# A gated recurrence whose spreading and summing products go into tiles of TensorE, with its softmax on ScalarE

### What is the reference?

```python
q = softmax(hidden_states @ Wq)          # over all 256 features
s = softmax(hidden_states @ Wf)
k = 1.0 - s
g = log(s)
v = hidden_states @ Wi
# split into heads of 16; then for each token:
S = S * exp(g)[..., None] + k[..., None] * v[..., None, :]
o = einsum('bhk,bhkv->bhv', q * 16 ** -0.5, S)
return o @ Wo
```

### Which lines change?

The values of a head are reordered in the weights, so that v comes out with features on the partitions (`vt`), in four quarters of 32 partitions. GpSimd takes the differences of v in two operations a group. A spread is now a product with 32 rows from one quarter, and four of them, one for each quarter, fill the four banks of `gla_ps`; they are issued in two halves of two. The contraction is four products into 32 partitions each. The scan adds the increment and then multiplies by `at` (U above), and takes its increments as the first operand. ScalarE normalizes, takes the exponentials from PSUM with the maximum as a bias and the sum as a second output, and divides; VectorE is left with the maximum, the reciprocal, the product of v with the sum of q, and the residual. `repeat`, `weigh`, `gla_after` and the products with `falls` and `nexts` go. The loop over pairs of groups becomes straight code. The output is the same function.

```diff
+GLA_SLOTS = (("z0", "w0"), ("y0",), ("z1", "w1"), ("r0",), (), ("r1",), (), ("r2",), (), ("r3",), (), ("v0",),
+             ("t2", "t0"), ("y1",), ("t3", "t1"), ("v1",))
+GLA_AHEAD = ("z0", "z1", "v0", "v1", "r0", "r1", "r2", "r3", "t2", "t0", "t3", "t1")
+GLA_AFTER = ("y0", "y1")
+GLA_SCALARE = "zvt"
...
-        falls = c.sb(st, "gla_falls", [P, L])
-        nexts = c.sb(st, "gla_nexts", [P, T])
...
+        spreads = c.sb(st, "gla_spreads", [P, 4, P])
+        place = c.sb(st, "gla_place", [P, 4, QUARTER])
+        sums = c.sb(st, "gla_sums", [P, P])
+        less = c.sb(st, "gla_less", [P, B])
...
-        v = c.sb(st, "gla_v", [P, G, D])
-        fall = c.sb(st, "gla_fall", [P, 2, G, D])
-        after = c.sb(st, "gla_after", [P, 2, G, D])
-        wide = c.sb(st, "gla_wide", [P, 4, G, P])
-        weight = c.sb(st, "gla_weight", [P, G, H])
+        low, total = (c.sb(st, f"gla_{n}", [P, G * 2]) for n in ("low", "total"))
+        vt = c.sb(st, "gla_vt", [P, KD, G, L])
+        fall = c.sb(st, "gla_fall", [P, KD, G, L])
...
-        state = c.sb(st, "gla_state", [P, 4, G, L])
-        taken = c.sb(st, "gla_taken", [P, 4, G, T])
-        ot = c.sb(st, "gla_ot", [P, KD, N])
+        state = c.sb(st, "gla_state", [P, QUADS, G, L])
+        taken = c.sb(st, "gla_taken", [P, 2, QUADS, G, T])
+        extra = c.sb(st, "gla_extra", [P, KD, N])
+        ot = c.sb(st, "gla_ot", [P, 2, KD, N])
...
-                    for w in range(nu):
-                        pool.wait_ge(state_ready, nu * g + w + 1)
-                        pool.wait_ge(o_sum, nu * g + w + 1)
-                        pool.tensor_tensor(taken[:, w % 4], state[:, w % 4, :, 1:], qt[:, q, w // DH],
-                                           ALU.mult).then_inc(taken_ready, 1)
...
+                def differences(g, m):
+
+                    pool.wait_ge(px_read, GLA_PX[f"v{m}", g] + 1)
+                    if g:
+                        pool.wait_ge(spread, 2 * (SETS * (g - 1) + 4 * m + 4))
+                    pool.tensor_tensor(fall[:, m, :, 1:], vt[:, m, :, :T], vt[:, m, :, 1:],
+                                       ALU.subtract).then_inc(fallen, 1)
+
+                def take(g, s, q):
+                    n = SETS * g + s
+                    pool.wait_ge(state_ready, QUADS * n + q + 1)
+                    if q == 0 and n >= 2:
+                        pool.wait_ge(o_sum, n - 1)
+                    pool.tensor_tensor(taken[:, s % 2, q], state[:, q, :, 1:], qt[:, g % 2, s // 4],
+                                       ALU.mult).then_inc(taken_ready, 1)
...
+                    elif kind == "v":
+                        for m in range(KD):
+                            last = pe.matmul(bank[:, 0, :N], wv[:, m, k * P:(k + 1) * P], zt[:, m, :],
+                                             start=m == 0, stop=m == KD - 1)
+                    elif kind == "w":
+                        last = pe.matmul(bank[:, 0, :N], sums[:], qt[:, g % 2, k].rearrange("p j t -> p (j t)"),
+                                         start=True, stop=True)
...
+                def increments(g, s, half):
+
+                    n, m, i = SETS * g + s, s // 4, s % 4
+                    if n:
+                        pe.wait_ge(state_ready, QUADS * (n - 1) + 2 * half + 2)
+                    if i == 0 and half == 0:
+                        pe.wait_ge(fallen, KD * g + m + 1)
+                    for q in (2 * half, 2 * half + 1):
+                        at_rows = slice(QUARTER * q, QUARTER * (q + 1))
+                        last = pe.matmul(ps[:, q, :G * L], spreads[at_rows, i, :],
+                                         fall[at_rows, m].rearrange("p j t -> p (j t)"), start=True, stop=True)
                     last.then_inc(spread, 1)
...
-                    pe.wait_ge(taken_ready, r + 5)
-                    if e == 0 and not first:
-                        pe.wait_ge(o_ready, KD * g + m - 1)
-                    pe.matmul(po[:, m, :N], place[:, e, :], taken[:, w % 4].rearrange("p j t -> p (j t)"),
-                              start=e == 0, stop=e == DH - 1).then_inc(o_sum, 1)
-                    if e == 0:
-                        pe.wait_ge(weighed, g + 1)
-                        for j in range(G):
-                            pe.matmul(po[:, m, j * T:(j + 1) * T], after[:T, q, j, m * P:(m + 1) * P],
-                                      c.ident[:T, :T], start=False, stop=False)
...
+                def contract(g, s):
+                    n, m, i = SETS * g + s, s // 4, s % 4
+                    pe.wait_ge(taken_ready, QUADS * (n + 1))
+                    if i == 0 and g:
+                        pe.wait_ge(o_ready, KD * (g - 1) + m + 1)
+                    for q in range(QUADS):
+                        last = pe.matmul(po[QUARTER * q:QUARTER * (q + 1), m, :N], place[:, i, :],
+                                         taken[:, s % 2, q].rearrange("p j t -> p (j t)"), start=i == 0, stop=False)
+                    if i == 3:
+                        pe.wait_ge(py_read, GLA_PY[f"w{m}", g] + 1)
+                        for q in range(QUADS):
+                            last = pe.matmul(po[QUARTER * q:QUARTER * (q + 1), m, :N],
+                                             c.ident[:, QUARTER * q:QUARTER * (q + 1)], extra[:, m, :],
+                                             start=False, stop=True)
+                    last.then_inc(o_sum, 1)
...
+                        if s + 1 < SETS:
+                            increments(g, s + 1, half)
+                        elif g + 1 < NG:
+                            increments(g + 1, 0, half)
+                        if half == 0 and s:
+                            contract(g, s - 1)
+                        elif half == 0 and g:
+                            contract(g - 1, SETS - 1)
+                        for x, of in gla_slot(g, t):
+                            step(x, of)
...
+                def normalize_group(g):
+                    for j in range(G):
+                        b = G * g + j
+                        last = act.activation(z[:T, j, :], c.resid[:T, b, :], ACT.Identity, bias=less[:T, b:b + 1],
+                                              scale=c.rstd[:T, b:b + 1])
+                    last.then_inc(z_ready, 1)
 
                 def exponential(g, j):
-                    act.wait_ge(less_ready, G * g + j + 1)
-                    x = rows[:T, j].rearrange("p n d -> p (n d)")
-                    act.activation(x, x, ACT.Exp).then_inc(exp_ready, 1)
+                    act.wait_ge(low_ready, G * g + j + 1)
+                    for n in range(2):
+                        last = act.activation(rows[:T, j, n, :], py[:T, 0, n * D:(n + 1) * D], ACT.Exp,
+                                              bias=low[:T, 2 * j + n:2 * j + n + 1],
+                                              accum_out=total[:T, 2 * j + n:2 * j + n + 1])
+                    last.then_inc(exp_ready, 1)
+                    act.wait_ge(exp_ready, G * g + j + 1)
+                    act.sem_inc(py_read, 1)
+
+                def divide(g, j):
+                    act.wait_ge(inverted, G * g + j + 1)
+                    for n in range(2):
+                        last = act.activation(rows[:T, j, n, :], rows[:T, j, n, :], ACT.Copy,
+                                              scale=total[:T, 2 * j + n:2 * j + n + 1])
+                    last.then_inc(rows_ready, 1)
...
-                def repeat(r, q, w):
-
-                    m, e = w // DH, w % DH
-                    act.wait_ge(spread, r + 1)
-                    column = fall[:L, q, :, m * P:(m + 1) * P].rearrange("p j (h d) -> p j h d", d=DH)[:, :, :, e:e + 1]
-                    act.activation(wide[:L, w % 4].rearrange("p j (h k) -> p j h k", k=DH),
-                                   column.to_broadcast([L, G, NH2, DH]), ACT.Copy).then_inc(repeated, 1)
...
+                        dve.tensor_reduce(low[:T, 2 * k:2 * k + 2], py[:T, 0, :].rearrange("p (n d) -> p n d", n=2),
+                                          AX.X, ALU.max, negate=True).then_inc(low_ready, 1)
+                        return
+                    if kind == "w":
+                        dve.tensor_tensor(extra[:, k, :].rearrange("p (j t) -> p j t", j=G),
+                                          py[:, 0, :N].rearrange("p (j t) -> p j t", j=G), vt[:, k, :, 1:],
+                                          ALU.mult).then_inc(py_read, 1)
                         return
...
-                    link.after(dve.tensor_reduce(sums, rows[:T, j], AX.X, ALU.add))
-                    link.after(dve.reciprocal(sums, sums))
-                    dve.tensor_scalar(rows[:T, j, 0, :], rows[:T, j, 0, :], total[:T, 2 * j:2 * j + 1],
-                                      DH ** -0.5, ALU.mult, ALU.mult)
-                    dve.tensor_scalar(rows[:T, j, 1, :], rows[:T, j, 1, :], total[:T, 2 * j + 1:2 * j + 2],
-                                      None, ALU.mult).then_inc(rows_ready, 1)
```

(18 more changed lines are left out.)

### What did one profiled run look like?

How to read it: one execution, slowest core, us unless ns; L and a number is a source line. 1 busy time by engine, 2 the same in 40 slices (tenths; PEclk the granted TensorE clock), 3 DMA queues, 4 the chain that set the end, 5 groups by cost and what they waited for, 6 DMA issues and landing times. The chain is left out here.

```text
span 4070.8 us, 70687 instructions
## 1 busy us (share of the span) xinstructions
PE 3267.7 (80%) x27254; PEld 2520.8 (62%) x27254; DVE 2768.3 (68%) x5034; ACT 1742.5 (43%) x2418; POOL 696.9 (17%) x511
## 2 busy tenths in 40 slices
PE   6999998288839988995967989866778888627996
PEld 5777776288826766765754555544546666526996
DVE  5777774268747766675666787877778898774553
ACT  2766673044405544552003333326645555402442
POOL 0000000434451001101003545440011010011010
PEclk8999996589969999996988999988989999758998
DMA  2000000365420000000001000000000000000001
GB/s 83 1 1 1 1 1 1 105 210 200 166 59 2 2 2 10 2 2 21 0 0 42 1 1 0 0 0 0 0 12 2 1 2 2 1 0 26 10 5 37
DMA packets 47433, 103.11 MB, mean 25 GB/s; under 512 B 12853, under 2 KB 32036, under 8 KB 40740
## 3 DMA queue, kind: packets, MB, share of 16 engines
q1 hardware_dynamic: 39288, 86.46, 6.4%
q0 software_dynamic: 7904, 13.29, 1.1%
HBM read 80.68 MB, written 19.01 MB: 24 GB/s over the span
## 5 line engine op out<-in xcount | busy, mean ns | idle before, releaser
L2434 POOL TENSOR_TENSOR gla_taken<-gla_state,gla_qt 128x456 f32<-128x456 f32 x256 | 278.6, 1100 | 280.2 <-DVE gla_state L2665 191.0
L2665 DVE TENSOR_TENSOR_SCAN gla_state<-gla_at,gla_ps 128x460 f32<-128x460 f32 x256 | 267.9, 1095 | 32.3 <-DVE gla_rows L2621 8.0
L2502 PE MATMUL gla_po<-gla_taken,gla_place 128*128 128x456 f32 x512 | 242.5, 557 | 0.0
L2493 PEld LDWEIGHTS gla_ps<-ident,gla_wide 115*128 115x128 f32 x1024 | 116.6, 144 | 153.1 <-issue 84.4
L535 PE MATMUL rff_pa<-rff_cosines 128*114 128x114 f32 x1024 | 200.1, 278 | 5.2 <-ACT rff_cosines L607 5.2
L2083 PE MATMUL top_py<-top_w,top_zt 128*114 x768 | 180.2, 397 | 23.1 <-DVE top_w L2099 23.1
L1362 PE MATMUL xmoe_py<-xmoe_w,xmoe_inner 128*114 128x256 f32 x1536 | 192.5, 281 | 1.2 <-DVE xmoe_inner L1390 1.2
L601 ACT ACTIVATE rff_size<-rff_less,rff_br 128x912 f32<-128x912 f32 x128 | 134.4, 1050 | 137.2 <-DVE rff_less L690 136.5
L1362 PEld LDWEIGHTS xmoe_py<-xmoe_w,xmoe_inner 128*114 128x114 f32 x1536 | 189.2, 176 | 4.9 <-issue 1.2
L535 PE MATMUL rff_pa<-rff_sines 128*114 128x114 f32 x1024 | 190.8, 269 | 0.0
L1390 DVE TENSOR_TENSOR xmoe_inner<-xmoe_inner 128x912 fp32r<-128x912 f32 x64 | 70.9, 1108 | 175.5 <-ACT xmoe_inner L1380 175.5
(11 more groups left out here) (595 smaller groups left out, 8553.9 us busy)
## 6 DMA issues: line engine op xcount, KB each, us to landing
blocks_w<-in_top_w SPq DMA_DIRECT2D x44, 1024.0 KB, 6.6
top_xd<-first_zero SPq DMA_DIRECT2D x1, 5632.0 KB, 18.4
blocks_x<-top_xd SPq DMA_DIRECT2D x22, 256.0 KB, 4.2
top_yd<-blocks_y POOLq DMA_DIRECT2D x22, 256.0 KB, 4.2
xmoe_w<-in_xmoe_w SPq DMA_DIRECT2D x16, 256.0 KB, 2.8
out<-resid SPq DMA_DIRECT2D x1, 3648.0 KB
patches<-in_patches SPq DMA_DIRECT2D x8, 444.0 KB, 6.7
blocks_b<-in_top_b SPq DMA_DIRECT2D x22, 128.0 KB, 3.5
```

Of the source, the lines that this page charges most:

```text
L2434: pool.tensor_tensor(taken[:, w % 4], state[:, w % 4, :, 1:], qt[:, q, w // DH], ALU.mult).then_inc(taken_ready, 1)
L2493: last = pe.transpose(ps[:, w % 4, j * L:(j + 1) * L], wide[:L, w % 4, j, :], c.ident[:L, :L])
L2502: pe.matmul(po[:, m, :N], place[:, e, :], taken[:, w % 4].rearrange("p j t -> p (j t)"), start=e == 0, stop=e == DH - 1).then_inc(o_sum, 1)
L2665: dve.tensor_tensor_scan(state[:, w % 4].rearrange("p j t -> p (j t)"), at[:, q, w // DH].rearrange("p j t -> p (j t)"), ps[:, w % 4, :G * ...
```

### How fast was the old version?

| what | value |
|---|---|
| time, median of 3 runs | 4071.9 us (4063.74 to 4072.82) |
| profiled execution, its own time | 4072.45 us |
| its span in the profile | 4070.8 us |
| first scan of the stage, start | 2187.1 us |
| last scan of the stage, start | 2704.5 us |
| TensorE busy over the span | 3267.7 us (80%) |
| VectorE busy over the span | 2768.3 us (68%) |

### What did the forecast say?

The prediction took TensorE to bound the recurrence: 46 us busy plus 5 us of waits makes 51 us a group in place of 65. Eight groups save 112 us, giving 3960 us, range 3928 to 4005 us.

### Faster or slower?

The edit saved 2.5% of the run time.

The changed kernel takes 3968.43 us (median of 4 runs, 3955.59 to 3976.78) against 4072.05 us before: a ratio of 0.9747, 95% interval 0.9717 to 0.9777, or 103.6 us less. The prediction was 3960 us, in a range of 3928 to 4005.

The account below looks back on a forecast made before the run.

Parts of the forecast that it names:

- TensorE sets the pace: In the gated recurrence, TensorE bounds a group of 32 steps: busy 58.31 us of 65, against 50.49 for VectorE.
- TensorE's new busy time: In a recurrence group, spreads, contraction sets, projections, output, v, key sums and transposes together cost TensorE 46 us.
- The added waits: In the recurrence, TensorE and VectorE wait on each other, adding 5 us a group to TensorE's 46.
- Tiles side by side: From the differential stage: four tiled products of 456 columns on 32 rows run in the time of one, 1.04 us.
- The strongest way to the other side: Contraction tiles not side by side: 40 products cost 38 us, not 10.4; kernel 4144 us; chance of slower 0.06.
- VectorE's new group: In a recurrence group, scans, maximum reductions, residual and statistics, reciprocals and products with v cost VectorE 42 us against 50.49.

### Why was the prediction right on the time and wrong on what paces the stage?

**The main cause.** The change took work from both engines that pace the recurrence: the tiles took it from TensorE, and the softmax on ScalarE took it from VectorE. Together they gave 103.6 us, and neither alone gave half of that. With the softmax put back on VectorE and all else kept, the tiles too, the kernel took 4062.82 us, 8.1 us less than the kernel before beside it (4070.89); with the softmax moved alone, the kernel before took 4028.45 us, 42.4 us less. From first to last scan the three gains are 17.8, 49.4 and 100.8 us. TensorE's busy time there fell by 100.7 us, from 468.06 to 367.34, and its waits (the time in which it is not busy) stayed at 49.3 us. The largest piece of that is the sums over keys, 242.5 us as whole products and 68.4 + 18.4 us as four column tiles side by side; with whole products put back, the changed kernel took 4041.01 us in place of 3968.43. Of the 83.0 us by which the stage was longer with the softmax put back, 51.9 were the same products of TensorE at a granted clock of 0.81 in place of 0.91, and 31.1 its waits.

**The step that failed: "TensorE sets the pace".** It was read from 58.31 us busy of 65, against 50.49 for VectorE. The prediction did say that the two engines wait on each other, but it gave that 5 us a group and counted the gain as TensorE's alone. By that step the relief of VectorE was a matter of room: moving the softmax alone should have given next to nothing (0 to 10 us were expected of that run), and it gave 42.4; putting it back cost 94.4 where at most 25 were expected. In the kernel before, 39.1 of TensorE's 49.3 us of waits hung on VectorE's work between the scans: with the softmax moved alone, 10.2 us were left, and TensorE was busy for 457.77 of 468.00 us. Two engines that hand work to each other paced the stage by turns.

**TensorE's new busy time, "46 us a group".** Measured 367.34 / 8 = 45.9 us. The number fits by luck, as two misses cancel: at the full clock a middle group takes 43.75 us, as the changed kernel showed when the residual's statistics were moved behind the fourth scan of the next group (a clock of 1.00 in its middle groups, and 3936.85 us), and the fall of the clock to 0.91 put the rest back on. No fall of the clock was reckoned with.

**The added waits, "5 us a group".** Measured 49.3 / 8 = 6.2 us. They were put down to slots with a projection, which hold more work for TensorE than two scans cover. Some 20 us are of that kind: 22 waits of about 0.94 us, in the slots between two projections, where TensorE has less to do than the scans take. The longest ones stand elsewhere: six times, behind the output and the statistics at a seam between groups, TensorE waited 1.61 us and then ran at half the clock, and behind one of them VectorE waited 5.80 us for TensorE's sums of q. The group came to 416.6 / 8 = 52.1 us against 51, and the gain to 100.8 us in the stage against 112, or 103.6 us in the kernel's time.

**Tiles side by side.** The prediction took from another stage of the network that four tiles run in about the time of one product. This step held. A set of four sums in column tiles takes 0.98 us in the timeline of the changed kernel, against 242.5 / 256 = 0.95 us for one whole product before. Four whole products in a row, as in the kernel with the sums put back, overlap and take 3.33 us. The Trainium skill, "TensorE: Matmul & The Clock Gate", section "Measured speedup vs the span model", has 2.38 times for three column tiles and 3.07 for four row tiles; the trace here has 3.33 / 0.98 = 3.4 for four column tiles of 456 columns.

**The strongest way to the other side, 4144 us if the tiles of the sums did not run side by side.** They did. The price was too high as well: it took 40 whole products, 38 us a group in place of 10.4, and so a group of 74 us, with no waits added. With the sums as whole products, one after the other, the kernel took 4041.01 us, and a group 495.40 / 8 = 61.9 us, 60.1 of them busy. The 32 products of the sums took 218.4 / 8 = 27.3 us a group (one whole product, and not four, then closed each half), and the other work ran faster, as the clock rose from 0.91 to 0.98.

**VectorE's new group, "42 us".** Measured 317.05 / 8 = 39.6 us. ScalarE had the room: 103.18 us busy in the stage, half of the 205.43 before, since the repeating of columns (146.9 us) went.

### What carries over to other kernels?

Where two engines wait on each other and are busy for 90% and 78% of a stage, as TensorE and VectorE were here, price a change on both: ask for each part what the other engine leaves of it. Here the two parts gave 17.8 and 49.4 us in the stage alone, and 100.8 together. A saving on TensorE that opens gaps can lower its clock and be paid back in longer products (0.91 after the change in place of 0.99), so read the granted clock of the stage beside the busy time, and look at what TensorE waits for just before its products double in length. Work in line on the partner engine is best put where that engine is idle anyway: moving the residual's statistics, 2.3 us a group on VectorE, from behind the output to behind the fourth scan of the next group gave 31.6 us here.

### What did the runs show of the hardware that was not expected?

More work made a kernel faster: with the softmax on VectorE, giving TensorE spreads over all 128 rows in place of row tiles took the time from 4062.82 to 4021.07 us. TensorE was busy for 419.21 of 499.60 us at a clock of 0.81 without it, and for 416.95 of 468.50 us at 0.99 with it. The Trainium skill, "TensorE: Matmul & The Clock Gate", section "What's actually happening", says that the default is the throttled state and that activity releases the throttle; the rows agree in that the clock fell behind waits of TensorE (1.61 us at six seams between groups of the changed kernel, 1.96 us with the softmax back) and was 1.00 in the middle groups where the statistics had been moved and the wait at the seam was gone. That it fell behind waits so short, in a stage where TensorE was busy most of the time, was not expected.

The length of one wait does not decide it. First the kernel before, then the changed kernel with its spreads alone over all 128 rows:

```profile
2377.03 0.61 PE L2493 MATMUL gla_ps<-ident,gla_wide 115*128 115x115 f32 x4 [1.79 <-DVE gla_state L2665]
2377.48 0.94 PE L2502 MATMUL gla_po<-gla_taken,gla_place 128*128 128x456 f32 x2
```

```profile
2290.69 3.36 PE L2517 MATMUL gla_ps<-gla_fall,gla_wholes 128*128 128x460 f32 x4 [1.04 <-DVE gla_state L2684]
...
2295.56 1.71 PE L2517 MATMUL gla_ps<-gla_fall,gla_wholes 128*128 128x460 f32 x4
```

Behind 1.79 us the products kept their length, and behind 1.04 us a pair took 3.36 us, where the next one took 1.71. Nor do row tiles alone hold the clock down: with the statistics moved, and also with the sums put back as whole products, the middle groups ran at 1.00 with the row tiles in place. What decides between the two levels stays open.
